# Banded attention maxima computed in 32-query by 157-key tiles instead of 64-query by 189-key tiles

## The chip, the cores and the metric

The kernel runs on one core of one Trainium2 chip. The metric is the device time of one launch in microseconds. The core has five engines that run their own instruction streams and meet at semaphores: PE (matmuls, with PEld for the loads of the stationary operand), DVE, ACT, POOL, and SP, which here only starts transfers. Matmuls write PSUM, which has eight banks of 512 fp32 words per partition; this kernel uses four of them as ring "d", three as ring "a", and one as "s".

## The reference, cut to what matters

The program is a stack of four residual blocks over 4 sequences of 512 tokens and 128 channels. The first block is a six-layer transformer with 16 heads of 8 channels, in which a query sees itself and the 125 keys before it:

```python
delta = q_pos - k_pos
valid = (delta >= 0) & (delta <= PAST_CTX)          # PAST_CTX = 125
for l in range(LAYERS):                             # 6
    q = (x @ Wq.T + bq).reshape(B, T, HEADS, HEAD_DIM)
    ...
    scores = jnp.einsum('bqhd,bkhd->bhqk', q, k) / jnp.sqrt(HEAD_DIM)
    scores = jnp.where(valid[None, None], scores, neg)
    attn = jax.nn.softmax(scores, axis=-1)
    o = jnp.einsum('bhqk,bkhd->bqhd', attn, v).reshape(B, T, C)
    ...
    x = _ln(x + o, ln1_g[l], ln1_b[l])
    ff = gelu(x @ W1[l].T + b1[l]) @ W2[l].T + b2[l]
    x = _ln(x + ff, ln2_g[l], ln2_b[l])
```

After it come a gated two-projection mixer, one causal 16-head attention, and a mixture of 3 of 8 experts. The change touches only the six-layer part.

## The kernel before, in words

The six layers times four sequences make 24 banded units, numbered u; four causal units follow. Everything is laid out on slots g: a unit starts every 16 slots, and each engine walks the slots in the same order and does in a slot what the tables of due times give it (`maxima_due`, `exps_due`, `sums_due` and others). So each engine has one fixed order of instructions, in which up to three neighbouring units are interleaved, and the semaphores only decide when each goes.

For a unit, scores are made twice. First come the **maxima** (softmax needs each query's largest score): PE writes scores with queries on partitions into two banks of ring "d", and DVE takes the largest along the free axis (`tensor_reduce`, L1008) into `mx`. `mx` is negated, split into two bf16 parts, turned by PE (L589), copied by ACT and sent by SP (L1499) into two spare rows of `qpack`. Then the **scores** proper (L430, L504, L511 into ring "a") come with the maximum subtracted by the matmul itself, ACT takes the exponential into `probs` (L802), and PE multiplies by the values into "s" (L530, fp32). The tail of a unit turns the sums (L601), normalises, projects (L622), adds and normalises (DVE L1099 to L1119, PE L632), and runs the hidden layer (PE L637, ACT L880, PE L647).

In bf16, 8 heads times 6 product parts and the two rows of maxima fit 64 partitions. So the 128x128 array is used as four quadrants of 64x64: `quarters()` goes over e (which half of the rows, and which of two banks) and h (which half of the output partitions), and four matmuls to the four quadrants run beside one another. "64*64" in a row of the profile is the stationary tile's rows and columns.

The maxima of one unit are 16 groups: couple 0 to 3 by tb 0 to 3, each group two blocks of 64 queries for four quadrants. tb 0 holds the first 128 queries and uses its own mask (L455, 258 columns) and 129 keys for each block. The others, tb 1 to 3, 12 groups for a unit and 288 in all, do this: `edges` (L430) writes the band mask into the outer 63 columns at either side of each 189-column block (the middle 63 are valid for all 64 queries) with `start=True`, 4 matmuls of 252 columns; then 8 matmuls (L464) of 189 columns add the scores, stationary 62 rows by 64 queries. DVE then reduces each of the two banks, 2 x 189 = 378 columns. `wait_maxima` makes PE wait until DVE has emptied the bank pair used two groups ago. `edges` also serves the scores proper, for ring "a".

Of the kernel before, what the change touches and what calls it, by code (L numbers as in the profile page):

```python
# [1 line left out]

# [43 lines left out]
KEYS = 576  # L46
SPAN = 189
EDGE = 63
HEADED = SEQ + 1
BLOCK = 2 * VW  # L50
NCHUNKS = 9
# [165 lines left out]
def whole_phase(nc, env):  # L217
# [63 lines left out]
    with ExitStack() as ctx:  # L281
        def sb(name, shape, dt=F32):
            return ctx.enter_context(nc.sbuf_tensor(name, shape, dt))
# [6 lines left out]

        ident, identb = sb("ident", [P, P]), sb("identb", [P, P], BF16)
        band, band_first = sb("band", [P, SPAN], BF16), sb("band_first", [P, 2, P + 1], BF16)
        bands = sb("bands", [P, SPAN + 2 * (P + 1)])
        max_row, minus_half, zero = sb("max_row", [P, 1]), sb("minus_half", [P, 2 * TILES]), sb("zero", [P, 1])
        
# [125 lines left out]
        def _(pe):  # L421
# [11 lines left out]
            def corner(bank, e, h, col, first, start):  # L433
                rows = slice(64 * e, 64 * e + 64)
                pe.matmul(bank[64 * h:64 * h + 64, col:col + 64], identb[rows, rows], band[rows, first:first + 64],
                          start=start, stop=False, skip_group_check=True)

            def wait_maxima(u, couple, tb):
                if needed(D.before("max", u, 2 * couple + 1, tb)):
                    pe.wait_ge(d_emptied, D.before("max", u, 2 * couple + 1, tb))  # L440
                if couple == 0 and tb == 0:
                    pe.wait_ge(q_packed, (u + 1) * PACKED)
                    pe.wait_ge(k_packed, (u + 1) * PACKED)
                    if u == 0:
                        pe.wait_ge(masks_ready, 3)
                return u % BUFS, [d_ps[D.bank("max", u, 2 * couple + e, tb)] for e in range(2)]

            def maxima(u, couple, tp):
                buf, banks = wait_maxima(u, couple, tp)
                for e, h in quarters():  # L450
                    rows = slice(64 * e, 64 * e + 64)
                    if tp:
                        edges(banks[e], e, h)
                    else:
                        pe.matmul(banks[e][64 * h:64 * h + 64, 0:2 * (P + 1)], identb[rows, rows],  # L455
                                  band_first[rows, :, :].rearrange("p t k -> p (t k)"),
                                  start=True, stop=False, skip_group_check=True)
                width = SPAN if tp else P + 1
                for n in range(2):
                    t = 2 * tp + n  # L460
                    k0 = 64 * t - 124 if tp else 0
                    for e, h in quarters():
                        rows, pair = slice(64 * e, 64 * e + BODY), PAIRS // 2 * h + couple
                        mm = pe.matmul(banks[e][64 * h:64 * h + 64, n * width:(n + 1) * width],  # L464
                                       qpack[rows, buf, pair * SEQ + 1 + 64 * t:pair * SEQ + 65 + 64 * t],
                                       kpack[rows, buf, pair, k0:k0 + width],
                                       start=False, stop=True, skip_group_check=True)
                        if n and (e, h) in ((0, 1), (1, 0)):
                            mm.then_inc(d_filled, 1)

            def causal_maxima(u, couple, tb):
# [263 lines left out]
            for g in range(TOTAL):  # L735
                for u, couple, tb in maxima_due(g):
                    if causal(u):
                        causal_maxima(u, couple, tb)
                    else:
                        maxima(u, couple, tb)  # L740
                for u, couple, b in exps_due(g):
                    scores(u, couple, b)
                for u in due(g, QP):
                    project(u, "q")
                for u in due(g, KP):
                    project(u, "k")
                for u in due(g, *VP):
                    project_v(u)
                for u in banded_due(g, VP[0] + 1):
                    project_last(u)  # L750
                for u in causal_due(g, PHASE):
                    project_phase(u)
                for half in range(2):
                    for u in due(g, MAX0 + 9 + 8 * half, MAX0 + 11 + 10 * half):
                        turn_parts(u, half)
                for u, group, b in sums_due(g):
                    weighted(u, group, b)
                for u in due(g, *TAIL):
                    turn_sums(u, 0)
                    turn_sums(u, 1)  # L760
                for u in due(g, TAIL[0] + CAT, TAIL[1] + CAT):
                    turn_heads(u)
                for u in banded_due(g, TAIL[0] + OUT):
# [24 lines left out]
                for b, r in experts_due(g, 0):  # L788
                    expert_hidden(b, r)
                for b, r in experts_due(g, 2):  # L790
                    expert_out(b, r)
# [188 lines left out]
        def _(dve):  # L980
# [17 lines left out]
            def maxima(u, v, tb):  # L998
# [5 lines left out]
                    for t, col in CAUSAL_TILES[tb]:  # L1004
                        red = dve.tensor_reduce(out[:, t:t + 1], bank[:, col:col + 64 * (t + 1)], AX.X, ALU.max)  # L1005
                else:
                    width = SPAN if tb else P + 1
                    red = dve.tensor_reduce(out[:, 2 * tb:2 * tb + 2],  # L1008
                                            bank[:, 0:2 * width].rearrange("p (t k) -> p t k", k=width), AX.X, ALU.max)
                red.then_inc(d_emptied, 1)  # L1010

            def parts(u, half):
# [219 lines left out]
            def masks():  # L1232
                dve.wait_ge(ident_loaded, 16)
                dve.wait_ge(band_loaded, 32)
                dve.tensor_copy(identb[:, :], ident[:, :]).then_inc(masks_ready, 1)
                dve.tensor_copy(band[:, :], bands[:, 0:SPAN]).then_inc(masks_ready, 1)
                dve.tensor_copy(band_first[:, :, :].rearrange("p t k -> p (t k)"), bands[:, SPAN:]
                                ).then_inc(masks_ready, 1)

# [402 lines left out]
```

## Time and profile before

| | |
|---|---|
| time, median of 3 runs | 1344.12 us (1343.77 to 1348.72) |
| time of the profiled execution | 1351.89 us |
| span of the profiled execution | 1350.1 us |
| busy: PE, DVE, ACT, POOL | 1058.2, 804.8, 779.0, 404.6 us |
| 24 banded units | from about 44 us to about 940 us of the span, one every 37 us or so |

The profiled execution is a run of its own, 0.6% above the median; durations are read from it and differences are carried over to the median. Busy time of an engine counts what it executes; a matmul's row counts from its start to its last result, so matmuls that run side by side or follow closely overlap.

### The profile page before, as it was taken

The page shows a single profiled execution, that of the slowest core. Times are in us where ns is not written, and L with a number is a line of the kernel's source. Part 1 is how long each engine was busy: PE and PEld are TensorE (multiplying, and loading weights), DVE is VectorE, ACT ScalarE, POOL GpSimd, SP SyncE. Part 2 cuts the span into 40 slices and gives each one's busy share as a digit, 9 for nine tenths or more (in the row PEclk, how much of TensorE's full clock was granted, in tenths as well). Part 3 has the DMA queues.
Part 4 walks back from the last instruction along what each step waited for, and adds up shares of the span by engine and source line. Part 5 has one row for each costly group of instructions (what it writes and reads, how often), then busy time and mean ns, then how long its engine had stood idle before and what let it go on. Part 6 is the DMA issues. An engine that isn't in the chain of part 4 may idle for free.

```text
span 1350.1 us, 46954 instructions
## 1 busy us (share of the span) xinstructions
PE 1058.2 (78%) x20080; PEld 730.1 (54%) x20080; DVE 804.8 (60%) x2451; ACT 779.0 (58%) x1419; POOL 404.6 (30%) x544
## 2 busy tenths in 40 slices
PE   1466989889898888987989889878656778887835
PEld 0244666666666666665666666656434434544524
DVE  2456667666666677765766666675477765543111
ACT  5144656666666665655666666666445657566532
POOL 4313233332223333322333232333445242202020
PEclk9777999999999999998999999988768879989968
DMA  4211212213211211231221321110201023010110
GB/s 130 47 50 50 50 50 50 51 50 85 47 41 39 79 39 46 50 85 50 50 51 50 85 47 41 41 34 3 48 2 48 7 45 96 10 49 10 48 55 8
DMA packets 72626, 64.79 MB, mean 48 GB/s; under 512 B 16226, under 2 KB 66914, under 8 KB 72418
## 3 DMA queue, kind: packets, MB, share of 16 engines
q1 hardware_dynamic: 72418, 61.78, 17.9%
q8 instruction: 159, 2.61, 0.8%
q14 instruction: 49, 0.40, 0.1%
HBM read 15.70 MB, written 1.05 MB: 12 GB/s over the span
## 4 chain that ended last, share of the span: by engine, by line
PE 44%; ACT 15%; DVE 14%; POOL 8%; issue 8%; SPq 7%; DMA 4%; POOLq 0%; ACTq 0%; DVEq 0%
PE s L530 5%; DVE mx L1008 4%; PE d L647 4%; PE a L511 4%; ACT probs L802 4%; SPq L1492 4%; PE d L730 3%; PE a L430 3%; DMA qpack<-mrows 3%; PE a L637 2%; PE a L719 2%; PE d L545 2%; PE d L430 2%; PE d L557 2%; SPq L1499 2%
## 5 line engine op out<-in xcount | busy, mean ns | idle before, releaser
L802 ACT ACTIVATE probs<-a 128x443 f32<-128x443 f32 (+2 forms) x736 | 358.3, 538 | 273.6 <-PE a L511 270.5
L1008 DVE TENSOR_REDUCE mx<-d 128x2 f32<-128x378 f32 (+1 forms) x768 | 346.8, 510 | 101.3 <-PE d L464 101.2
L530 PE MATMUL s<-probs,vals 128*32 128x189 f32 (+5 forms) x3968 | 191.4, 318 | 14.7 <-ACT probs L802 14.5
L530 PEld LDWEIGHTS s<-probs,vals 128*32 128x32 f32 x3968 | 122.2, 111 | 56.0 <-ACT probs L802 20.1
L511 PE MATMUL a<-qpack,kpack 64*64 64x189 bf16 (+4 forms) x3968 | 143.1, 243 | 0.0
L430 PE MATMUL d<-band,identb 64*64 64x252 bf16 x1152 | 89.5, 301 | 54.1 <-DVE mx L1008 44.4
L464 PE MATMUL d<-kpack,qpack 62*64 62x189 bf16 (+1 forms) x3072 | 128.3, 243 | 0.0
L430 PE MATMUL a<-band,identb 64*64 64x252 bf16 x1152 | 85.0, 285 | 47.3 <-DMA qpack<-mrows 32.0
L1005 DVE TENSOR_REDUCE mx<-d 128x1 f32<-128x512 f32 (+7 forms) x256 | 98.4, 447 | 30.5 <-PE d L479 30.3
L1334 POOL TENSOR_SCALAR veps<-mv 128x4 f32<-128x4 f32 x48 | 11.0, 228 | 327.4 <-DVE mv L1109 327.3
L637 PE MATMUL a<-xmid,w 128*128 128x512 f32 x192 | 94.5, 617 | 4.6 <-ACT hid L880 4.6
L647 PE MATMUL d<-w,hid 128*128 128x128 f32 x768 | 92.1, 278 | 0.0
L464 PEld LDWEIGHTS d<-kpack,qpack 62*64 62x64 bf16 x3072 | 90.9, 111 | 0.8
L430 PEld LDWEIGHTS d<-band,identb 64*64 64x64 bf16 x1152 | 33.2, 105 | 107.0 <-DVE mx L1008 65.1
L647 PEld LDWEIGHTS d<-w,hid 128*128 128x128 f32 x768 | 87.6, 192 | 3.0 <-issue 0.2
L1363 POOL TENSOR_SCALAR nveps<-nmv 128x4 f32<-128x4 f32 x36 | 8.3, 231 | 255.7 <-DVE nmv L1144 255.6
L511 PEld LDWEIGHTS a<-qpack,kpack 64*64 64x64 bf16 x3968 | 83.8, 111 | 0.9 <-issue 0.3
L1353 POOL TENSOR_TENSOR scaled<-ztok,rowt 128x512 f32<-128x512 f32 x48 | 60.9, 1268 | 50.9 <-DVE ztok L1119 50.9
L662 PE MATMUL a<-ident,xres 128*128 128x128 f32 x64 | 16.1, 400 | 68.2 <-ACT xres L890 36.7
L545 PE MATMUL d<-state,wqk 128*128 128x512 f32 x112 | 68.0, 693 | 1.6 <-ACT probs L802 0.9
L430 PEld LDWEIGHTS a<-band,identb 64*64 64x64 bf16 x1152 | 34.2, 107 | 64.5 <-issue 26.9
L1099 DVE TENSOR_TENSOR y<-d,xres 128x512 f32<-128x512 f32 x48 | 33.2, 691 | 58.0 <-PE d L647 52.8
(180 smaller groups left out, 1940.4 us busy)
## 6 DMA issues: line engine op xcount, KB each, us to landing
kpack<-kparts SPq DMA_DIRECT2D x168, 128.2 KB, 3.0
qpack<-qparts SPq DMA_DIRECT2D x168, 128.0 KB, 3.1
qpack<-mrows SPq DMA_DIRECT2D x224, 4.0 KB
w<-in_w SPq DMA_DIRECT2D x12, 256.0 KB, 3.9
w<-in_wa SPq DMA_DIRECT2D x12, 256.0 KB, 3.3
w<-in_wb SPq DMA_DIRECT2D x12, 256.0 KB, 3.5
rowt<-in_rowt SPq DMA_DIRECT2D x6, 384.0 KB, 3.4
stream<-in_x SPq DMA_DIRECT2D x4, 256.0 KB, 4.0
```

Source lines behind the costliest of these rows:

```text
L430: pe.matmul(out, identb[rows, rows], rhs.unsqueeze(1).to_broadcast([64, 2, 2, EDGE]), start=True, stop=False, skip_group_check=True)
L464: mm = pe.matmul(banks[e][64 * h:64 * h + 64, n * width:(n + 1) * width], qpack[rows, buf, pair * SEQ + 1 + 64 * t:pair * SEQ + 65 + 64 * ...
L511: mm = pe.matmul(banks[e][64 * h:64 * h + 64, col:col + w], kpack[rows, buf, pair, own + 64 * c:own + 64 * c + 64], qpack[rows, buf, first ...
L530: mm = pe.matmul(s_ps[32 * j:32 * j + 32, q0:q0 + w - skip], vals[:, u % 2, at:at + 32], probs[:, n % SETS, j, col + skip:col + w], start= ...
L545: pe.matmul(d_ps[D.bank(name, u)][:, :], wqk[:, weights_of(u), which * P:(which + 1) * P], state[:, u % BATCH, 1:HEADED], start=True, stop ...
L637: pe.matmul(a_ps[A.bank("hid", u, f)][:, :], w1[:, weights_of(u), f * P:(f + 1) * P], xmid[:, :], start=True, stop=True).then_inc(a_filled, 1)
L647: mm = pe.matmul(bank[:, i * P:(i + 1) * P], hid[:, u % 2, f, i * P:(i + 1) * P], w2[:, weights_of(u), f, :], start=(f == 0 and i == 0), s ...
L802: act.activation(probs[:, n % SETS, j, 0:width], a_ps[A.bank("exp", u, v, b)][:, 0:width], ACT.Exp, scale=SCALE).then_inc(a_emptied, 1)
L1005: red = dve.tensor_reduce(out[:, t:t + 1], bank[:, col:col + 64 * (t + 1)], AX.X, ALU.max)
L1008: red = dve.tensor_reduce(out[:, 2 * tb:2 * tb + 2], bank[:, 0:2 * width].rearrange("p (t k) -> p t k", k=width), AX.X, ALU.max)
L1353: pool.tensor_tensor(scaled[:, :, :], ztok[:, :, :], by.unsqueeze(1).to_broadcast([P, TILES, P]), ALU.mult).then_inc(scaled_ready, 1)
L1492: sp.dma_start(dest, parts_[:, n, :]).then_inc(packed, 16)
```

## The change: what it does

For tb 1 to 3, each block of 64 queries becomes two blocks of 32, and each sees 157 keys (32 + 125) instead of 189. The mask is written by `fringes`: the outer 31 columns at either side of a 157-column block, from a new tile `fringe`, still in the four quadrants of 64x64, 4 matmuls of 2 x 2 x 31 = 124 columns. Then 16 matmuls follow instead of 8: stationary 62 rows by 32 queries, moving 157 keys, output in 32 partitions at 64 h + 32 s. The two 32-query halves (s) lie above one another in partitions, in the same columns, so DVE reduces 2 x 157 = 314 columns for each bank. tb 0 keeps what it had, under the name `first_maxima`. DVE makes `fringe` at the start by four small copies. Lines of kernel.py move; L464 becomes L486 (small matmuls) and L470 (tb 0), the mask L430 becomes L445 for these groups.

```diff
+            def fringes(bank, e, h):
+                rows = slice(64 * e, 64 * e + 64)
+                out = bank[64 * h:64 * h + 64, 0:2 * STRIDE].rearrange("p (t a k) -> p t a k", a=2, k=WINDOW + 1)
+                pe.matmul(out[:, :, :, 0:FRINGE], identb[rows, rows],
+                          fringe[rows, :, 0:FRINGE].unsqueeze(1).to_broadcast([64, 2, 2, FRINGE]),
+                          start=True, stop=False, skip_group_check=True)
...
             def maxima(u, couple, tp):
                 buf, banks = wait_maxima(u, couple, tp)
                 for e, h in quarters():
...
-                width = SPAN if tp else P + 1
-                for n in range(2):
-                    t = 2 * tp + n
-                    k0 = 64 * t - 124 if tp else 0
+                    fringes(banks[e], e, h)
+                for n, s in itertools.product(range(2), range(2)):
+                    q0 = 128 * tp + 64 * n + 32 * s
                     for e, h in quarters():
                         rows, pair = slice(64 * e, 64 * e + BODY), PAIRS // 2 * h + couple
-                        mm = pe.matmul(banks[e][64 * h:64 * h + 64, n * width:(n + 1) * width],
-                                       qpack[rows, buf, pair * SEQ + 1 + 64 * t:pair * SEQ + 65 + 64 * t],
-                                       kpack[rows, buf, pair, k0:k0 + width],
+                        at = 64 * h + 32 * s
+                        mm = pe.matmul(banks[e][at:at + 32, n * STRIDE:n * STRIDE + NARROW],
+                                       qpack[rows, buf, pair * SEQ + 1 + q0:pair * SEQ + 33 + q0],
+                                       kpack[rows, buf, pair, q0 - 124:q0 - 124 + NARROW],
                                        start=False, stop=True, skip_group_check=True)
-                        if n and (e, h) in ((0, 1), (1, 0)):
+                        if n and s and (e, h) in ((0, 1), (1, 0)):
                             mm.then_inc(d_filled, 1)
...
-                    width = SPAN if tb else P + 1
+                    width, step = (NARROW, STRIDE) if tb else (P + 1, P + 1)
                     red = dve.tensor_reduce(out[:, 2 * tb:2 * tb + 2],
-                                            bank[:, 0:2 * width].rearrange("p (t k) -> p t k", k=width), AX.X, ALU.max)
+                                            bank[:, 0:2 * step].rearrange("p (t k) -> p t k", k=step)[:, :, 0:width],
+                                            AX.X, ALU.max)
```

PE's order of instructions, inside a banded unit where the scores proper (ring "a") stand behind a group of maxima (ring "d"). Before:

```order
L430 MATMUL d<-band,identb 64x2x2x63 x4
L464 MATMUL d<-kpack,qpack 64x189 x8
L430 MATMUL a<-band,identb 64x2x2x63 x4
L504 MATMUL a<-band,identb 64x129 x4
L511 MATMUL a<-qpack,kpack 64x189 x8
L511 MATMUL a<-qpack,kpack 64x129 x4
```

The same place of the changed kernel:

```order
L445 MATMUL d<-fringe,identb 64x4x31 x4
L486 MATMUL d<-kpack,qpack 32x157 x16
L434 MATMUL a<-band,identb 64x2x2x63 x4
L526 MATMUL a<-band,identb 64x129 x4
L533 MATMUL a<-qpack,kpack 64x189 x8
L533 MATMUL a<-qpack,kpack 64x129 x4
```

Nothing has changed places: the group of maxima has 20 matmuls instead of 12, with 32-column stationary tiles between neighbours that have 64.

PE's order some groups later in the same unit, where the products with the values (L530) stand behind a group. Before:

```order
L430 MATMUL d<-band,identb 64x2x2x63 x4
L464 MATMUL d<-kpack,qpack 64x189 x8
L530 MATMUL s<-probs,vals 32x189 x8
L530 MATMUL s<-probs,vals 32x1 x4
L430 MATMUL d<-band,identb 64x2x2x63 x4
L464 MATMUL d<-kpack,qpack 64x189 x8
L632 MATMUL a<-ident,ztok 128x128 x4
```

Of the changed kernel:

```order
L445 MATMUL d<-fringe,identb 64x4x31 x4
L486 MATMUL d<-kpack,qpack 32x157 x16
L552 MATMUL s<-probs,vals 32x189 x8
L552 MATMUL s<-probs,vals 32x1 x4
L445 MATMUL d<-fringe,identb 64x4x31 x4
L486 MATMUL d<-kpack,qpack 32x157 x16
L654 MATMUL a<-ident,ztok 128x128 x4
```

The order is again the same; here the neighbour behind the group had another tile shape than 64x64 before the change too. Of the 288 changed groups 194 have a 64x64 neighbour behind them and 94 another shape.

## Rows read from the trace of the kernel before

**Rows 1.** The page: the span, and busy time of each engine.
```profile
span 1350.1 us, 46954 instructions
PE 1058.2 (78%) x20080; PEld 730.1 (54%) x20080; DVE 804.8 (60%) x2451; ACT 779.0 (58%) x1419; POOL 404.6 (30%) x544
```

**Rows 2.** One stretch: PE, PEld, DVE, ACT, POOL busy us, PEclk, DMA share, GB/s.
```profile
450.00:550.00 100.00, 90.49 (x1892) 65.75 (x1896) 66.25 (x190) 63.82 (x114) 29.41 (x32) 0.98 0.23 56
```

**Rows 3.** Who waited for whom, 50 to 930 us: total us, times, longest.
```profile
PE d L430 <- DVE mx L1008: 43.6, 88, 3.9
PE a L430 <- DMA qpack<-mrows: 32.0, 19, 7.8
```

**Rows 4.** The chain that ended last: shares, 44 to 940 us; pieces of one unit.
```profile
by line: issue 8.9%; DVE mx L1008 6.8%; SPq L1492 5.9%; PE d L647 5.9%; PE s L530 5.6%; PE a L511 5.6%; ACT probs L802 5.1%; PE a L430 4.1%; DMA qpack<-mrows 4.0%; PE d L430 3.4%; ACT L880 3.2%; SPq L1499 3.1%; PE d L545 3.0%; PE d L464 2.8
...
526.70 0.23 PE d L430 x4
...
541.45 0.23 PE d L430 x4
```

**Rows 5.** Timeline, PE and DVE, 525 to 535 us: start us, us, instructions.
```profile
525.07 0.23 PE L589 MATMUL a<-identb,mparts 128*32 128x128 bf16 x1
525.09 0.36 PE L530 MATMUL s<-probs,vals 128*32 128x188 f32 x3
...
528.77 0.30 PE L430 MATMUL d<-band,identb 64*64 64x252 bf16 x4
528.88 0.69 DVE L1099 TENSOR_TENSOR y<-d,xres 128x512 f32<-128x512 f32 x1 [0.24 <-PE d L622]
528.90 0.33 PE L464 MATMUL d<-kpack,qpack 62*64 62x189 bf16 x8
529.07 0.28 PE L430 MATMUL a<-band,identb 64*64 64x252 bf16 x4
529.18 0.17 PE L504 MATMUL a<-band,identb 64*64 64x1 bf16 x4
529.21 0.34 PE L511 MATMUL a<-qpack,kpack 64*64 64x189 bf16 x12
529.48 1.07 PE L530 MATMUL s<-probs,vals 128*32 128x189 f32 x24
...
530.48 0.30 PE L455 MATMUL d<-band_first,identb 64*64 64x258 bf16 x4
...
530.81 1.64 DVE L1008 TENSOR_REDUCE mx<-d 128x2 f32<-128x378 f32 x4
...
531.84 0.30 PE L430 MATMUL d<-band,identb 64*64 64x252 bf16 x4 [0.63 <-DVE mx L1008]
531.97 0.33 PE L464 MATMUL d<-kpack,qpack 62*64 62x189 bf16 x8
532.24 0.89 PE L530 MATMUL s<-probs,vals 128*32 128x189 f32 x24
...
533.40 1.92 DVE L1008 TENSOR_REDUCE mx<-d 128x2 f32<-128x378 f32 x4
...
534.46 0.30 PE L430 MATMUL d<-band,identb 64*64 64x252 bf16 x4 [0.20 <-DVE mx L1008]
```

**Rows 6.** Groups by shape: count, busy us, mean ns, idle before.
```profile
L1008 DVE TENSOR_REDUCE mx<-d 128x2 f32<-128x378 f32 x576 | 280.1, 541 | 79.9 <-PE d L464 79.9
...
L464 PE MATMUL d<-kpack,qpack 62*64 62x189 bf16 x2304 | 99.7, 249 | 0.0
...
L1008 DVE TENSOR_REDUCE mx<-d 128x2 f32<-128x258 f32 x192 | 72.2, 418 | 21.4 <-PE d L464 21.2
...
L464 PE MATMUL d<-kpack,qpack 62*64 62x129 bf16 x768 | 28.6, 225 | 0.0
```

**Rows 7.** Timeline, 512 to 545 us: PE ahead of the scores of a unit.
```profile
517.58 0.30 PE L430 MATMUL d<-band,identb 64*64 64x252 bf16 x4 [0.20 <-DVE mx L1008]
...
519.26 0.30 PE L430 MATMUL a<-band,identb 64*64 64x252 bf16 x4 [1.21 <-DMA qpack<-mrows]
```

More of the change, by code:

```diff
@@ L1 @@
+import itertools
 from contextlib import ExitStack
@@ L48 @@
 EDGE = 63
+NARROW, FRINGE = 157, 31
+STRIDE = 2 * (WINDOW + 1)
 HEADED = SEQ + 1
@@ L292, in whole_phase @@
         band, band_first = sb("band", [P, SPAN], BF16), sb("band_first", [P, 2, P + 1], BF16)
+        fringe = sb("fringe", [P, 2, WINDOW + 1], BF16)
         bands = sb("bands", [P, SPAN + 2 * (P + 1)])
@@ L446, in wait_maxima, with first_maxima @@
                 return u % BUFS, [d_ps[D.bank("max", u, 2 * couple + e, tb)] for e in range(2)]
+            def first_maxima(u, couple):
+                buf, banks = wait_maxima(u, couple, 0)
+                width = P + 1
+                for e, h in quarters():
+                    rows = slice(64 * e, 64 * e + 64)
+                    pe.matmul(banks[e][64 * h:64 * h + 64, 0:2 * width], identb[rows, rows],
+                              band_first[rows, :, :].rearrange("p t k -> p (t k)"),
+                              start=True, stop=False, skip_group_check=True)
+                for t in range(2):
+                    for e, h in quarters():
+                        rows, pair = slice(64 * e, 64 * e + BODY), PAIRS // 2 * h + couple
+                        mm = pe.matmul(banks[e][64 * h:64 * h + 64, t * width:(t + 1) * width],
+                                       qpack[rows, buf, pair * SEQ + 1 + 64 * t:pair * SEQ + 65 + 64 * t],
+                                       kpack[rows, buf, pair, 0:width],
+                                       start=False, stop=True, skip_group_check=True)
+                        if t and (e, h) in ((0, 1), (1, 0)):
+                            mm.then_inc(d_filled, 1)
             def maxima(u, couple, tp):
@@ L450, in maxima @@
                 for e, h in quarters():
[L451 to L457, printed above, removed]
-                width = SPAN if tp else P + 1
-                for n in range(2):
-                    t = 2 * tp + n
-                    k0 = 64 * t - 124 if tp else 0
+                    fringes(banks[e], e, h)
+                for n, s in itertools.product(range(2), range(2)):
+                    q0 = 128 * tp + 64 * n + 32 * s
                     for e, h in quarters():
                         rows, pair = slice(64 * e, 64 * e + BODY), PAIRS // 2 * h + couple
-                        mm = pe.matmul(banks[e][64 * h:64 * h + 64, n * width:(n + 1) * width],
-                                       qpack[rows, buf, pair * SEQ + 1 + 64 * t:pair * SEQ + 65 + 64 * t],
-                                       kpack[rows, buf, pair, k0:k0 + width],
+                        at = 64 * h + 32 * s
+                        mm = pe.matmul(banks[e][at:at + 32, n * STRIDE:n * STRIDE + NARROW],
+                                       qpack[rows, buf, pair * SEQ + 1 + q0:pair * SEQ + 33 + q0],
+                                       kpack[rows, buf, pair, q0 - 124:q0 - 124 + NARROW],
                                        start=False, stop=True, skip_group_check=True)
-                        if n and (e, h) in ((0, 1), (1, 0)):
+                        if n and s and (e, h) in ((0, 1), (1, 0)):
                             mm.then_inc(d_filled, 1)
@@ L738, in _ @@
                         causal_maxima(u, couple, tb)
+                    elif tb == 0:
+                        first_maxima(u, couple)
                     else:
@@ L1236, in masks @@
                 dve.tensor_copy(band[:, :], bands[:, 0:SPAN]).then_inc(masks_ready, 1)
+                for r in range(0, P, 32):
+                    rows = slice(r, r + 32)
+                    dve.tensor_copy(fringe[rows, :, :].rearrange("p a k -> p (a k)")[:, 0:NARROW],
+                                    bands[rows, r % 64:r % 64 + NARROW])
                 dve.tensor_copy(band_first[:, :, :].rearrange("p t k -> p (t k)"), bands[:, SPAN:]
```

## The prediction

> **What bounds the kernel now.** I read the page first [rows 1]: PE is busy 78% of the span, DVE 60%. The split by stretch sharpens it: in 100 us of the banded units PE is busy 90 us and DVE 66 us, at a granted clock of 0.98 [rows 2], that is nearly all the time at the upper level of 2.4 GHz; so here PE is the bound, not DVE. The waits say how much of PE's remainder belongs to the maxima: between 50 and 930 us PE waits 43.6 us for DVE's reduces in 88 places, and 32.0 us in 19 places for the transfer of the maxima into `qpack` [rows 3]. The chain that ended last agrees: the reduces hold 6.8% of those 896 us (61 us), while the matmuls of the maxima, L430 and L464 on "d", hold 3.4% and 2.8% (56 us together) [rows 4]. The change makes the first smaller and alters the second; both sides are of one size, so the answer lies in what one group costs PE.
>
> **DVE's part.** A reduce of 378 columns takes 541 ns, one of 258 takes 418 ns [rows 6]: 123 ns for 120 columns, 1.02 ns a column. 314 columns instead of 378 save 64 x 1.02 = 66 ns each, 576 x 66 ns = 38 us of DVE's busy time. Four back to back hold DVE 1.92 us, so they start (1.92 - 0.54) / 3 = 0.46 us apart [rows 5], and that will be 0.40. The step between the two blocks becomes 252 words; the column count sets the price here, and I take nothing for it.
>
> **PE's part, one group, as it is.** The mask starts at 528.77, the scores at 528.90, the next group on "a" at 529.07 [rows 5]: 0.30 us from group to group. The eight matmuls of 189 columns are two sets of four quadrants, 0.17 us in all, 0.083 a set. Between L464 of 129 and of 189 columns lie 24 ns for 60 columns, 0.40 ns a column [rows 6], so 189 columns are 0.076 us: four quadrants run fully beside one another.
>
> **What a new tile shape costs.** This is the term that decides. Look at what follows a row and how its start stands to the row's end [rows 5]. L464 starts at 528.90 and lasts 0.33, to 529.23; the next 64x64 row starts at 529.07, 0.16 before that end. The same L464 at 531.97 lasts to 532.30, and L530, whose tile is 128x32, starts at 532.24, only 0.06 before the end: 0.27 us after L464's start instead of 0.17. L511 to L530 is the same (end 529.55, start 529.48, 0.07), and L530 to L455 back into 64x64 too (end 530.55, start 530.48, 0.07). It is not the change from bf16 to fp32: L589 is bf16, L530 behind it fp32, both 128x32, and they start 0.02 apart, at 525.07 and 525.09. So PE lets the old shape's work run nearly out before it starts another shape, 0.10 us later than otherwise. Behind such a start, or behind a wait, the first set also takes about 0.025 us longer to give way to the second (mask to scores 0.13 us at 528.77, though 252 columns need 0.40 x 252 = 0.10).
>
> Before, a whole group and most of its neighbours are 64x64. Now the mask is 64x64 and the small matmuls 64x32, so each of the 288 groups has a new change of shape inside, and 194 have a second one behind them; the other 94 had one there already.
>
> **One group afterwards.** The mask has 124 columns instead of 252, so it lasts 0.30 - 128 x 0.0004 = 0.25 us, and the small ones start 0.07 before that: 0.18 us after the mask, against 0.13 now. If all eight tiles of 64x32 run side by side, 16 matmuls are two sets of 157 columns, 0.065 us each: the second set starts 0.065 + 0.025 + 0.005 later, its last matmul 0.015 after its first, that one lasts 0.249 - 32 x 0.0004 = 0.236, and the neighbour starts 0.07 before its end. Sum: 0.18 + 0.095 + 0.015 + 0.166 = 0.456, and the neighbour's own first set pays the 0.025: 0.48 us instead of 0.30, **+0.18 us**. Where the neighbour had another shape already, the sum before is 0.13 + 0.27 = 0.40, now 0.456: +0.06. All groups together: 194 x 0.18 + 94 x 0.06 = 41 us more on PE's side, as much as DVE saves.
>
> No row shows 64x32 tiles side by side. The bounds: 24 matmuls of L530 on 128x32, half of them on each pass of fp32, finish in 1.07 us [rows 5] where one alone takes over 0.3, so four column tiles with four different moving operands do run together; and the quadrants show that two row halves do. Both together would be the sum above. If only four tiles run at a time, two more sets of 0.07 come in: +0.32 and +0.20 a group, 81 us in all. I take the first, because each half of it has its row.
>
> **The skill weighed against the trace.** L430, L504 and L511 on "a", 20 matmuls, go from 529.07 to 529.48 [rows 5], 0.41 us with the change of shape behind them. The Trainium skill, page "TensorE: Matmul & The Clock Gate", section on the 56 ns gap, says that start-to-start never drops below about 25 ns however small a matmul is. By that rule those 20 alone would need 0.50 us and the new group also 0.50, so +0.20 for a group where my sum has +0.18; the trace does not agree, since 20 fit into 0.41, and I go by the trace.
>
> **What of it reaches the end.** One unit takes 37 us. The chain of the unit at 519 us passes through the matmuls of the maxima on PE at 526.70, 534.46 and 541.45 [rows 4, 5], and half through one more, at 522.65, which stands in front of a short wait for ACT; each has a 64x64 neighbour: 3.4 x 0.18 = +0.6 us. The groups at 528.77, 531.84 and 533.05 are covered by DVE, which begins on `y` at 528.88 and, with its statistics and scaling between the reduces of 530.81 and 533.40, works through to 534.46, while PE waits 0.63 and 0.20 us for it [rows 5]; that cover ends at +0.28 a group. The four groups ahead of 519.26 are covered by the transfer of the maxima: PE waits 1.21 us there [rows 7], more than 4 x 0.18 = 0.72. In DVE's stretch 528.88 to 534.46 four reduces of 378 columns end before PE's wait does, so that stretch gets 4 x 0.066 = 0.26 us shorter. Net +0.34 us a unit, 24 x 0.34 = +8 us. In about five units no transfer is waited for (19 waits [rows 3]), and DVE's stretch ahead of the next unit sets the start; an estimate of eight reduces in it gives -0.5 us each time, -2 us. At the lower clock, mostly before 150 us, the terms on PE double, +2 us. The four new copies at the start lie in DVE's wait for the first projections and cost nothing; without that cover they would be less than four times the 0.42 us of a 258-column reduce [rows 6].
>
> The sum is +8 to +9 us on the profiled 1351.89 us; carried to the median of 1344.12: **1353 us**, 0.7% slower. A measurement of this kernel can tell about 0.5%, 6.7 us, from no change: 1337.4 to 1350.8 counts as the same.
>
> **The rivals.**
> 1. *The small tiles run four at a time.* For it: no row shows eight. Against: L530's column tiles. Price on the chain: 3.4 x 0.32 = 1.1 us, less 0.26, and the cover in DVE's stretch breaks (3 x 0.32 = 0.96 against 0.83 of PE's waiting): +0.95 us a unit, +22 us, 1366 us; with the transfer's cover broken as well (4 x 0.32 = 1.28 against 1.21) and less hidden than I count, up to 1378.
> 2. *DVE decides, and the kernel gets faster.* If the 43.6 us of PE's waits for the reduces are what the chain really hangs on, each of the 88 gets shorter by two or three reduces, 0.13 to 0.2 us: 12 to 17 us, while PE's additions vanish in the waits that remain. It decides once the chain meets PE's groups in fewer than 1.5 places a unit instead of 3.4 (1.5 x 0.18 = 0.26). That gives 1332 to 1337. Against: PE is 90% busy.
> 3. *No drain between 64x64 and 64x32.* Then a group is 124 + 2 x 157 columns instead of 252 + 2 x 189: 192 x 0.40 ns = 0.08 us less; 3.4 x 0.08 + 0.26 = 0.53 us a unit, -13 us, 1331 us. Against: every change of shape in the rows has it. The Trainium skill, page "TensorEngine Tiling (Array Packing)", section "Key Properties", says that changing the tiling mode drains TensorE, and the trace agrees for the shapes it has.
> 4. *Nothing measurable*: losses at the low end, gains at the high end, 1340 to 1349.
>
> **How the numbers follow.** Forecast (eight side by side, drain, 1347 to 1362): 0.56. Rival 1: 0.17. Rival 2: 0.12. Rival 3: 0.07. Rival 4: 0.08. Slower: 0.36 of the forecast's 0.56 lies above 1350.8, and rival 1: 0.53. Same: the forecast's other 0.20 and rival 4, less a little, 0.27. Faster: rivals 2 and 3, 0.20. The range reaches down to the middle of rival 2 and up to the top of rival 1: 1333 to 1378. Since both signs are in it, the likeliest case's own range is 1347 to 1362.
>
> **What would show it.** In the changed trace: reduces at about 475 ns; the small matmuls 0.18 us after their mask, eight of them starting within some 0.02 us and the next eight 0.09 later (rival 1: four and four, 0.07 apart); the neighbour 0.48 us after the mask; PE's waits for the reduces down from 43.6 us; more PE busy time in each 100 us. If the neighbour starts 0.22 us after the mask, rival 3 holds; if PE's groups are as priced and the time falls, my reading of the chain was wrong.

## The result, and the profile after

The changed kernel takes 1362.99 us (median of 4 runs, 1359.31 to 1375.17) against 1344.97 us for the kernel before, measured beside it: ratio 1.0145, 95% interval 1.0094 to 1.0197, so 0.9% to 2.0% slower. In a second series it took 1363.35 us against 1345.97: ratio 1.0114, interval 1.0096 to 1.0133. The forecast was 1353 us, the range 1333 to 1378. The profile below is of the longest of the four runs, 1375.17 us.

The page of the changed kernel, span and busy time, answers to [rows 1]:

```profile
span 1373.4 us, 51566 instructions
PE 1095.1 (80%) x22384; PEld 730.8 (53%) x22384; DVE 774.0 (56%) x2455; ACT 779.3 (57%) x1419; POOL 404.4 (29%) x544
```

PE has 37 us more work and 2304 more matmuls, DVE 31 us less; the span is 23 us longer (in the profile of the second series 1361.6 us, 11.5 us longer). Little of what left DVE came off the time; of what came to PE about half went into it.

The groups by shape, as [rows 6]; columns are count, busy us, mean ns, idle before:

```profile
L1032 DVE TENSOR_REDUCE mx<-d 128x2 f32<-128x314 f32 x576 | 241.6, 472 | 86.1 <-PE d L486 86.0
L486 PE MATMUL d<-kpack,qpack 62*32 62x157 bf16 x4608 | 98.5, 241 | 0.0
L445 PE MATMUL d<-fringe,identb 64*64 64x124 bf16 x1152 | 73.8, 246 | 33.8 <-DVE mx L1032 23.9 <-DVE otok L1108 7.6 <-DVE krest L1058 0.9
```

The reduce fell from 541 to 472 ns, 69 ns where 66 were forecast; the gap of the 252-word step costs nothing.

The timeline of one unit of the changed kernel, PE, DVE and POOL (start us, us, instructions), over the stretch that answers to [rows 5]. A row that begins with reduces of 314 columns can hold some of tb 0, with 258, too:

```profile
538.69 1.16 PE L644 MATMUL d<-wo,ocat 128*128 128x128 f32 x8
...
539.77 0.25 PE L445 MATMUL d<-fringe,identb 64*64 64x124 bf16 x4
539.88 0.69 DVE L1124 TENSOR_TENSOR y<-d,xres 128x512 f32<-128x512 f32 x1 [0.47 <-PE d L644]
539.96 0.33 PE L486 MATMUL d<-kpack,qpack 62*32 62x157 bf16 x16
540.22 0.30 PE L434 MATMUL a<-band,identb 64*64 64x252 bf16 x4
540.35 0.17 PE L526 MATMUL a<-band,identb 64*64 64x1 bf16 x4
...
541.81 1.51 DVE L1032 TENSOR_REDUCE mx<-d 128x2 f32<-128x314 f32 x4
...
542.30 1.04 POOL L1365 TENSOR_TENSOR rstd<-veps,minus_half 128x4 f32<-128x4 f32 x1
...
542.71 0.25 PE L445 MATMUL d<-fringe,identb 64*64 64x124 bf16 x4 [0.33 <-DVE mx L1032]
542.89 0.33 PE L486 MATMUL d<-kpack,qpack 62*32 62x157 bf16 x16
543.37 0.89 PE L552 MATMUL s<-probs,vals 128*32 128x189 f32 x24
543.38 1.12 DVE L1144 TENSOR_SCALAR ztok<-y,mv,rstd 128x128 f32<-128x128 f32 x4
...
544.41 2.43 DVE L1032 TENSOR_REDUCE mx<-d 128x2 f32<-128x314 f32 x6
...
545.33 0.25 PE L445 MATMUL d<-fringe,identb 64*64 64x124 bf16 x4
545.51 0.33 PE L486 MATMUL d<-kpack,qpack 62*32 62x157 bf16 x16
545.77 0.30 PE L434 MATMUL a<-band,identb 64*64 64x252 bf16 x4
...
548.42 2.74 PE L659 MATMUL a<-xmid,w 128*128 128x512 f32 x6
```

Two things are to be read here. First PE: the mask starts at 539.77, the small matmuls at 539.96, 0.18 to 0.19 us later, and the neighbour at 540.22; a group is 0.44 to 0.45 us, where [rows 5] has 0.30. Sixteen matmuls take no more than 0.26 us from their start to the neighbour's. In the trace's single records the first eight start within 24 ns of one another and the next eight 79 ns after the first: the eight tiles of 64x32 run side by side. And the neighbour starts 0.07 us before the row's end (539.96 + 0.33 = 540.29 against 540.22), as at every change of shape. The neighbour's own first set gives way after 0.13 us (540.22 to 540.35), where it took 0.11 before (529.07 to 529.18).

Second DVE: its first four reduces, two of 314 and two of 258 columns, now take 1.51 us instead of 1.64, but ztok, the scaling of the rows, starts at 543.38, 3.50 us after y. It waits for POOL's `rstd`, which ends at 542.30 + 1.04 = 543.34. The same two instructions of the kernel before:

```profile
531.29 1.04 POOL L1336 TENSOR_TENSOR rstd<-veps,minus_half 128x4 f32<-128x4 f32 x1
...
532.37 1.12 DVE L1119 TENSOR_SCALAR ztok<-y,mv,rstd 128x128 f32<-128x128 f32 x4
```

There too ztok starts 0.04 us behind the end of `rstd`, and 3.49 us after y (528.88 to 532.37). So what the first reduces save is waited away.

Who waited for whom, 50 to 930 us, answers to [rows 3]:

```profile
PE a L434 <- DMA qpack<-mrows: 36.9, 23, 7.0
PE d L445 <- DVE mx L1032: 21.4, 47, 3.7
PE s L552 <- ACT probs L826: 11.4, 30, 3.4
```

PE's waits for the reduces went from 88 to 47 and from 43.6 to 21.4 us. Of the 88, 42 were of about 0.63 us and 42 of 0.20 us. The first are down to some 0.3 us; the second are gone from the view, which leaves out what is under 0.15 us. Part of that time now goes into PE's own longer groups, and in 30 places, where there were 5 before, a wait for ACT's exponentials comes last in front of the products with the values.

To see where in a unit the time went I cut each of the 23 banded units that have a successor at four marks on PE: the first matmul of turning the sums (L601), of the output projection (L622), of the hidden layer (L637), of the second layer (L647), and the next unit's first mark. The table holds the medians over the units in us, each from starts in one profile; the last column is the unit's sum against before.

| kernel | sums to output | output to hidden | hidden to second | second to next sums | sum of the first three, against before |
|---|---|---|---|---|---|
| before | 6.77 | 9.70 | 7.88 | 11.14 | |
| changed | 7.10 | 9.73 | 8.04 | 11.47 | +0.52 |
| changed, second series | 7.11 | 9.73 | 8.04 | 11.35 | +0.53 |
| narrow, in 64x64 tiles | 6.61 | 9.49 | 7.80 | 11.23 | -0.45 |
| shape alone | 7.26 | 9.95 | 8.12 | 11.24 | +0.98 |
| reduce of 314 alone | 6.77 | 9.57 | 7.88 | 11.16 | -0.13 |
| mask in 64x32 too | 6.85 | 9.62 | 7.92 | 11.21 | +0.04 |
| reduce of 126 alone | 6.77 | 9.43 | 7.88 | 11.13 | -0.27 |
| hybrid | 6.77 | 9.57 | 7.88 | 11.40 | -0.13 |
| hybrid, mask in 64x32 | 6.77 | 9.57 | 7.88 | 11.21 | -0.13 |

In most units the first three stretches repeat to some 0.01 us, so a median shows a change of 0.03 us. The others are longer: units with a stretch at the lower granted clock (a first stretch then takes about 1 us more), and the first unit, the one near 600 us and the last two in every kernel. How many units fall to the lower clock differs from one execution to the next, and a median leaves them out. The fourth stretch ends with the transfer of the maxima and scatters by a microsecond from unit to unit.

### The profile page after: what moved, and what is told of

It reads as the page before. It is cut to its first block, busy times and chain, and to the rows that moved or that the text cites. A ratio compares the mean times of both kernels' runs of the same rounds, so it can differ in the third digit from the quotient of the medians.

```text
span 1373.4 us, 51566 instructions
## 1 busy us (share of the span) xinstructions
PE 1095.1 (80%) x22384; PEld 730.8 (53%) x22384; DVE 774.0 (56%) x2455; ACT 779.3 (57%) x1419; POOL 404.4 (29%) x544
## 4 chain that ended last, share of the span: by engine, by line
PE 49%; ACT 14%; DVE 9%; POOL 8%; SPq 8%; issue 7%; DMA 4%; POOLq 0%; ACTq 0%; DVEq 0%
PE s L552 7%; SPq L1521 5%; PE a L533 5%; ACT probs L826 4%; PE a L434 4%; PE d L669 4%; DMA qpack<-mrows 3%; PE d L752 3%; PE d L567 3%; PE d L486 3%; SPq L1528 3%; PE a L741 2%; PE d L579 2%; PE a L659 2%; PE d L445 2%
## 5 line engine op out<-in xcount | busy, mean ns | idle before, releaser
L1032 DVE TENSOR_REDUCE mx<-d 128x2 f32<-128x314 f32 (+1 forms) x768 | 308.1, 458 | 107.0 <-PE d L486 86.0
L552 PE MATMUL s<-probs,vals 128*32 128x189 f32 (+5 forms) x3968 | 194.6, 321 | 21.3 <-ACT probs L826 18.9
L533 PE MATMUL a<-qpack,kpack 64*64 64x189 bf16 (+4 forms) x3968 | 146.1, 247 | 0.0
L434 PE MATMUL a<-band,identb 64*64 64x252 bf16 x1152 | 89.0, 299 | 55.2 <-DMA qpack<-mrows 36.9
L445 PE MATMUL d<-fringe,identb 64*64 64x124 bf16 x1152 | 73.8, 246 | 33.8 <-DVE mx L1032 23.9
L486 PE MATMUL d<-kpack,qpack 62*32 62x157 bf16 x4608 | 98.5, 241 | 0.0
L445 PEld LDWEIGHTS d<-fringe,identb 64*64 64x64 bf16 x1152 | 33.3, 105 | 88.0 <-DVE mx L1032 45.2
L659 PEld LDWEIGHTS a<-xmid,w 128*128 128x128 f32 x192 | 35.5, 195 | 59.3 <-issue 29.8
```

What stands on the lines that cost most here:

```text
L434: pe.matmul(out, identb[rows, rows], rhs.unsqueeze(1).to_broadcast([64, 2, 2, EDGE]), start=True, stop=False, skip_group_check=True)
L445: pe.matmul(out[:, :, :, 0:FRINGE], identb[rows, rows], fringe[rows, :, 0:FRINGE].unsqueeze(1).to_broadcast([64, 2, 2, FRINGE]), start=Tru ...
L486: mm = pe.matmul(banks[e][at:at + 32, n * STRIDE:n * STRIDE + NARROW], qpack[rows, buf, pair * SEQ + 1 + q0:pair * SEQ + 33 + q0], kpack[r ...
L533: mm = pe.matmul(banks[e][64 * h:64 * h + 64, col:col + w], kpack[rows, buf, pair, own + 64 * c:own + 64 * c + 64], qpack[rows, buf, first ...
L552: mm = pe.matmul(s_ps[32 * j:32 * j + 32, q0:q0 + w - skip], vals[:, u % 2, at:at + 32], probs[:, n % SETS, j, col + skip:col + w], start= ...
L659: pe.matmul(a_ps[A.bank("hid", u, f)][:, :], w1[:, weights_of(u), f * P:(f + 1) * P], xmid[:, :], start=True, stop=True).then_inc(a_filled, 1)
```

## The experiments

The first four were measured in one series with the kernel before (its median 1348.27 us), the last four in a second (1345.97 us).

### Narrow, but in 64x64 tiles

```diff
-                for n, s in itertools.product(range(2), range(2)):
-                    q0 = 128 * tp + 64 * n + 32 * s
+                for n in range(2):
+                    q0 = 128 * tp + 64 * n
...
-                        mm = pe.matmul(banks[e][at:at + 32, n * STRIDE:n * STRIDE + NARROW],
-                                       qpack[rows, buf, pair * SEQ + 1 + q0:pair * SEQ + 33 + q0],
+                        mm = pe.matmul(banks[e][at:at + 64, n * STRIDE:n * STRIDE + NARROW],
+                                       qpack[rows, buf, pair * SEQ + 1 + q0:pair * SEQ + 65 + q0],
...
```

> The changed kernel with its small matmuls back in 64x64 tiles: 8 matmuls of 157 keys, mask of 124 columns, DVE 314 columns; nothing but the tile shape (and with it the count) differs from the changed kernel. It leaves out 32 of the 189 keys that a block of 64 queries can need, so the maxima are only nearly those of the reference. Theory (the loss is the wait at each change of tile shape): one group falls from 0.44 us to 0.30 - 0.08 = 0.22 us, four such groups of a unit are on the chain, and DVE's part is worth 0.14 us a unit: 24 x (4 x 0.08 + 0.14) = -11 us against before, about 1334 us. Rival (shape costs nothing, the loss has another cause, as the layout with a step of 252 words): it stays near 1363 us.

Measured: 1341.38 us against 1348.27, ratio 0.9952 (0.9930 to 0.9974). PE's timeline of it, one group and its neighbour:

```profile
523.87 0.25 PE L445 MATMUL d<-fringe,identb 64*64 64x124 bf16 x4
523.95 0.31 PE L486 MATMUL d<-kpack,qpack 62*64 62x157 bf16 x8
524.09 0.28 PE L434 MATMUL a<-band,identb 64*64 64x252 bf16 x4
```

The group is 0.22 us, as worked out. Same columns as the changed kernel, same DVE, only the tile is 64 wide, with half as many small matmuls: the loss is gone and a gain of 0.3% to 0.7% is there. The medians of the first three stretches give -0.45 us a unit, -11 us, as expected; the time is only 7 us shorter, and by the interval at most 9. In this profile, of the slowest of the twelve runs, seven units behind the first have their first stretch at the lower clock, where the profile before has four, and the three stretches summed over the 23 units are only 1.9 us shorter. That is how the rest can be lost; that it was lost so in the other runs isn't shown. Against the changed kernel the step is -22 to -26 us by the ratios, and 23 by the table (0.97 us a unit): the shape is the whole of the loss, once the run with the mask in 64x32 tiles has ruled out the number of matmuls.

### The shape alone

```diff
-                    for e, h in quarters():
-                        rows, pair = slice(64 * e, 64 * e + BODY), PAIRS // 2 * h + couple
-                        mm = pe.matmul(banks[e][64 * h:64 * h + 64, n * width:(n + 1) * width],
...
+                    step = 32 if tp else 64
+                    for s in range(0, 64, step):
+                        for e, h in quarters():
+                            rows, pair = slice(64 * e, 64 * e + BODY), PAIRS // 2 * h + couple
+                            first = pair * SEQ + 1 + 64 * t + s
+                            mm = pe.matmul(banks[e][64 * h + s:64 * h + s + step, n * width:(n + 1) * width],
...
```

> The kernel before with only the tile shape changed: maxima of tb 1 to 3 in 16 matmuls of 62x32 tiles, still 189 keys, mask of 252 columns, DVE 378 columns. It computes what before computes. Theory: mask to scores 0.23 us, scores to the neighbour 0.083 + 0.025 + 0.015 + 0.18 = 0.30, a group 0.53 us instead of 0.30, with the neighbour's 0.02 about +0.24; four groups a unit on the chain, nothing back from DVE: 24 x 4 x 0.24 = +23 us, about 1368 us, above the changed kernel. Rival (DVE's narrower reduce is worth what the prediction gave it, 0.26 us a unit): then this kernel is at least 24 x 0.26 + 24 x 4 x 0.06 = 12 us above the changed one, 1375 us or more.

Measured: 1372.57 us against 1348.27, ratio 1.0187 (1.0158 to 1.0216), +25 us where +23 were expected. The group in its timeline:

```profile
521.68 0.30 PE L430 MATMUL d<-band,identb 64*64 64x252 bf16 x4
521.91 0.36 PE L467 MATMUL d<-kpack,qpack 62*32 62x189 bf16 x16
522.20 0.30 PE L430 MATMUL a<-band,identb 64*64 64x252 bf16 x4
```

The neighbour comes 0.52 us after the mask, +0.22, and its own first set pays another 0.02: 0.24 a group. The unit's first three stretches are 0.98 us longer, four times that: 0.49 in the first with its two groups, 0.24 in each of the others. Four groups a unit on the chain was right. Against the changed kernel the table has 0.46 us a unit, 11 us; the ratios have 0.4% to 0.7%, 6 to 10 us, each ratio with 0.2% to 0.5% either way. The theory wants 0.46 a unit (4 x 0.08 for the columns, 0.14 for DVE), the rival 0.50. They are too close for this run to tell what DVE's narrower reduce is worth; the next one does.

### DVE's part alone

```diff
-                    width = SPAN if tb else P + 1
+                    width, step = (157, SPAN) if tb else (P + 1, P + 1)
...
```

> The kernel before with only DVE's reduce changed: it reads the first 157 of each block's 189 columns (the maxima of the latter queries leave out up to 32 keys). Theory (POOL's rstd sets the time of DVE's scaling, so only the two reduces behind it shorten the chain): 24 x 0.13 = -3 us, 1342 us, and the stretch from y to the scaling of the rows stays 3.49 us. Prediction's pricing: 24 x 0.26 = -6 us and more where DVE sets the start of the next unit. Rival 2 of the prediction: -12 to -17 us.

The reduce then takes the first 157 of each 189 columns.

Measured: 1342.85 us against 1348.27, ratio 0.9975 (0.9954 to 0.9995); -3.4 us by the ratio, with an interval of -6 to -1. Rival 2 of the prediction, -12 to -17 us, is outside it. That is the smaller price; the interval alone would still let the 6 us stand. The table settles it: only one stretch moves, by 0.13 us, which is two reduces and not four. POOL and DVE in its timeline:

```profile
510.30 0.69 DVE L1100 TENSOR_TENSOR y<-d,xres 128x512 f32<-128x512 f32 x1 [2.29 <-PE d L647]
...
512.72 1.04 POOL L1337 TENSOR_TENSOR rstd<-veps,minus_half 128x4 f32<-128x4 f32 x1
...
513.79 1.11 DVE L1120 TENSOR_SCALAR ztok<-y,mv,rstd 128x128 f32<-128x128 f32 x4
```

From y to ztok there are again 3.49 us, and ztok starts 0.03 us behind the end of `rstd` (512.72 + 1.04 = 513.76).

### The mask in 64x32 tiles too

```diff
...
-                rows = slice(64 * e, 64 * e + 64)
-                out = bank[64 * h:64 * h + 64, 0:2 * STRIDE].rearrange("p (t a k) -> p t a k", a=2, k=WINDOW + 1)
-                pe.matmul(out[:, :, :, 0:FRINGE], identb[rows, rows],
+                rows, cut = slice(64 * e, 64 * e + 64), slice(64 * e + 32 * s, 64 * e + 32 * s + 32)
+                at = 64 * h + 32 * s
+                out = bank[at:at + 32, 0:2 * STRIDE].rearrange("p (t a k) -> p t a k", a=2, k=WINDOW + 1)
+                pe.matmul(out[:, :, :, 0:FRINGE], identb[rows, cut],
...
```

> The changed kernel with the mask in 64x32 tiles too: 8 mask matmuls of 124 columns instead of 4, so 24 matmuls in a group, all of one shape; the change of shape inside the group goes. It computes what the changed kernel computes. Theory (changes of shape cost, the number of matmuls does not): mask to scores falls from 0.18 to about 0.09 us where another shape stood ahead anyway, as for three of the four groups on the chain; the fourth has a 64x64 neighbour ahead and pays there what it saves inside: 24 x 3 x 0.08 = -6 us against the changed kernel, about 1357 us. Rival (each further matmul costs issue time, some 0.02 us): 8 more matmuls in 4 groups on the chain, 24 x 4 x 0.16 = +15 us, 1378 us.

Measured: 1358.47 us against 1348.27, ratio 1.0088 (1.0059 to 1.0116), below the changed kernel's 1.0145 and 1.0114. Two groups of it, each with its neighbour:

```profile
520.43 0.25 PE L446 MATMUL d<-fringe,identb 64*32 64x124 bf16 x8 [0.51 <-DVE otok L1110]
520.50 0.32 PE L488 MATMUL d<-kpack,qpack 62*32 62x157 bf16 x16
520.75 0.30 PE L434 MATMUL a<-band,identb 64*64 64x252 bf16 x4
...
523.90 0.25 PE L446 MATMUL d<-fringe,identb 64*32 64x124 bf16 x8
523.97 0.32 PE L488 MATMUL d<-kpack,qpack 62*32 62x157 bf16 x16
524.22 0.30 PE L434 MATMUL a<-band,identb 64*64 64x252 bf16 x4
```

24 matmuls in 0.32 us, where 20 took 0.44: the number of matmuls costs nothing here, the change of shape between mask and scores cost 0.11 us. By the table 0.48 us a unit are won back, though, not the 0.24 expected: each of the four groups gained 0.12 us instead of 0.08, and all four did, not three. The fourth is the group behind the turned sums, with a 64x64 neighbour ahead of it (first stretch 6.85 against 7.10). Before it starts at 520.43 PE has waited 0.51 us for DVE's `otok` and has run empty. It starts 0.04 us behind the end of `otok` (519.96 + 0.43), no later than the same group does with the shape unchanged in the kernel before (0.06): the change of shape in front of it costs nothing. 0.48 us a unit would be 11 us; by the ratios it is 3.5 to 8. The median lies 10 to 12 us above before, while the first three stretches are level. The profile can't show where these microseconds are: it is of the fastest of the six runs (1353.93 us), the profile before of a slow one (1351.89), and between the two spans there are only 2.1 us, less than the 3.5 by which the fourth stretch's sum is longer (its mean is 11.78 us against 11.63). So the changes of shape inside the groups explain 4 to 8 of the 15 to 20 us lost; what keeps this kernel above before is open.

### DVE's part, three times as large

```diff
-                    width = SPAN if tb else P + 1
+                    width, step = (63, SPAN) if tb else (P + 1, P + 1)
...
-                                            bank[:, 0:2 * width].rearrange("p (t k) -> p t k", k=width), AX.X, ALU.max)
+                                            bank[:, 0:2 * step].rearrange("p (t k) -> p t k", k=step)[:, :, 63 * (tb > 0):63 * (tb > 0) + width],
+                                            AX.X, ALU.max)
```

> The kernel before with DVE reading only the middle 63 of each block's 189 columns, 126 instead of 378 in a reduce (so the maxima leave out most keys): 252 x 1.02 = 0.26 us less for each of 576 reduces, 148 us of DVE's work gone. Theory (DVE bounds only what lies behind its scaling of the rows, at most two reduces and 0.5 us a unit, and then the next wait, ACT's exponentials ahead of the values matmuls, stands there): the stretch from the output projection to the hidden layer falls by 0.2 to 0.5 us, the rest stays: 24 x 0.35 = -8 us, about 1338 us. Rival (DVE's four reduces in that stretch count in full, and its stretch ahead of the next unit too): 24 x 1.0 to 1.5 us, -25 us or more, 1323 us.

Measured: 1338.41 us against 1345.97, ratio 0.9946 (0.9925 to 0.9967), -7 us. The reduces of this kernel are busy 147 us less (132.9 against 280.1), DVE in all 128 us less (676.5 against 804.8). The timeline around the scaling, and the waits from 50 to 930 us:

```profile
519.76 0.69 DVE L1100 TENSOR_TENSOR y<-d,xres 128x512 f32<-128x512 f32 x1 [0.62 <-PE d L622]
...
523.25 1.12 DVE L1120 TENSOR_SCALAR ztok<-y,mv,rstd 128x128 f32<-128x128 f32 x4 [0.44 <-POOL rstd L1337]
```

```profile
PE s L530 <- ACT probs L802: 28.8, 46, 3.8
PE d L430 <- DVE mx L1008: 7.7, 6, 3.4
```

DVE now stands idle 0.44 us in front of ztok, and the releaser is named: POOL's rstd. ztok is again 3.49 us behind y. And PE now waits for the reduces in 6 places instead of 88, and for ACT in front of the values in 46 instead of 5. The stretch fell by 0.27 us although its last two reduces alone save 0.5. The rival's 25 us or more is out: the interval ends at -10.

### Hybrid: 32-query tiles only where PE waits anyway

```diff
+WIDE = ((0, 1), (0, 2), (1, 3), (2, 1))
...
+                    elif (couple, tb) in WIDE:
+                        wide_maxima(u, couple, tb)
...
```

> Same result as the reference: groups whose matmuls stand on the chain (couple and tb 0,1; 0,2; 1,3; 2,1) keep the 64-query tiles of before, the other eight groups of a unit take the 32-query tiles of the changed kernel. Theory (PE's extra time is covered in those eight by waits for DVE, ACT or the transfer, and DVE's gain of 0.13 us a unit stays): -3 us against before, 1344 us or a little less. Rival (any extra time on PE, 90% busy, ends up in the total): 8 of 12 groups pay 0.06 to 0.14 us: 24 x 0.9 = +20 us less DVE's 3, near 1362 us.

Measured: 1350.30 us against 1345.97, ratio 1.0022 (0.9996 to 1.0048). `wide_maxima` is the group of before, and DVE reduces those four with 378 columns. Against the changed kernel in the same series (1.0114) 12 of its 15 us are back, so the four named groups carry most of the loss, and the rival's 1362 us is out. The first three stretches are as with the reduce of 314 alone (-0.13 us a unit): the four narrow groups that stand in them cost nothing, the one at 528.77 among them. But the 1344 us or less of the expectation wasn't reached either: that would be a ratio below 0.999, and the interval starts at 0.9996. Against the reduce of 314 alone (0.9975) some 6 us are missing. In the profile the fourth stretch is longer, 11.40 us against 11.14, 1.7 us in sum; whether its four narrow groups cost that, or the run's scatter does, isn't shown.

### Hybrid with the mask in 64x32 tiles

The edit of the hybrid and the one of the mask in 64x32 tiles together.

> As the hybrid, with the mask of the eight narrow groups in 64x32 tiles too, as in the run with the mask in those tiles. Theory: the extra time in the covered groups is smaller, the chain doesn't see it: 1342 to 1344 us, the same as the hybrid within the noise. Rival (covered groups count after all): 3 to 8 us below the hybrid.

Measured: 1349.27 us against 1345.97, ratio 1.0015 (0.9993 to 1.0036): the same as the other hybrid, as expected, though not at the 1342 to 1344 us that were named, and not told apart from before. Neither hybrid beats the kernel before, and no run that computes what the reference computes does.

### The changed kernel again

> The changed kernel unaltered, on the same chip and in the same rounds as the hybrids, for a narrower interval: four groups a unit at +0.165 us less 0.13 us for DVE, +0.53 us a unit, 24 x 0.53 = +13 us, and what the lower granted clock adds, 2 to 6 us: +15 to +19 us against before.

Measured: 1363.35 us (1359.84 to 1364.44), ratio 1.0114 (1.0096 to 1.0133): +15.3 us by the ratio, inside the +15 to +19 expected. Against before its profile has +0.34, +0.03 and +0.16 us in the first three stretches, the same as the first profile. The mean granted clock of the changed kernel's nine runs is 0.911, of the 50 runs of the kernel before in the two series 0.919; what that is worth was only estimated.

## Why the prediction came out as it did

**The price of a group on PE: right.** +0.18 us was forecast where the neighbour is 64x64. The neighbour starts 0.44 us after the mask instead of 0.30, and pays 0.02 at its own first set: +0.165. Eight tiles run side by side, so rival 1 falls, although the time alone, 1363 us, lies as near to its 1366 as to anything: it is just above the forecast's own 1347 to 1362. The shape change between 64x64 and 64x32 costs what the others cost, so rival 3 falls. Rival 4's 1340 to 1349 us lie outside both intervals. The 0.50 us that the prediction set beside its own sum for the 20 matmuls of a group didn't come either: they took 0.44 us, and 24 in one shape 0.32.

A MATMUL behind another shape starts 0.07 us before the end of the row ahead, behind its own shape some 0.16 us before it. The Trainium skill, page "TensorEngine Tiling (Array Packing)", section "Key Properties", says: "Changing tiling mode (not just tile) drains the TensorE". The trace agrees, but for the last 0.07 us, and the ends of rows are modelled by the profile; the starts alone say the same, 0.27 us against 0.17. The two kernels that change only the shape, one way and the other, show it as the cause: +25 us by the ratio, and from the changed kernel to the narrow one in 64x64 tiles 22 to 26 us less.

**The count of groups on the chain: mis-sized, 3.4 where it is 4.** The group at 522.65 was counted half, since in that unit a wait for ACT stood behind it; but that was one of the units at the lower clock. In most units it starts when DVE has finished `otok`, and nothing covers it. One unit later, and over 50 to 930 us, the kernel before has:

```profile
558.03 0.30 PE L430 MATMUL d<-band,identb 64*64 64x252 bf16 x4 [0.51 <-DVE otok L1083]
```

```profile
PE d L430 <- DVE otok L1083: 8.7, 17, 0.5
```

There `otok` ends at 557.97 and the mask starts at 558.03. The first stretch grew by 0.33 us, two whole groups.

The group at 528.77, which the chain's listing holds too, was rightly left out: the hybrid has it narrow at no cost.

**DVE's part: mis-sized, 0.14 us a unit where 0.26 was forecast.** The step "four reduces of 378 columns end before PE's wait does, so that stretch gets 4 x 0.066 = 0.26 us shorter" failed. The two reduces ahead of ztok stand beside POOL's statistics and rstd, which end later once the reduces are shorter; only the two behind ztok count. The rows for it were there before the change: ztok starts the moment rstd is ready. I had taken DVE's being busy without a gap for its being the bound, and it was busy without a gap because its reduces fill the wait for POOL almost exactly. Rival 2 rests on the same reading, and the run with a third of the columns refutes it.

**What remains.** With both terms put right the sum is 4 x 0.165 - 0.14 = 0.52 us a unit, 12.5 us for 24, and the table's medians have just that. The forecast of +8 to +9 had 0.34. The measured difference is 15 to 20 us by the ratios. Part of the rest is in the units that a median leaves out: summed over 23 units the first three stretches are 14.9 us longer than before, in both profiles of the changed kernel, where 23 medians would be 12. That excess stands in stretches at the lower clock, the first unit's among them (+1.5 us instead of 0.5). That has the size and the place of the prediction's +2 us, but the count of such stretches scatters from run to run by as much, so it isn't shown to come from the change.

Beyond the sum the two profiles differ: the fourth stretch is 5.2 and 2.4 us longer (272.7 and 269.9 us in sum, before 267.5), the start-up 2.7 and 0.4 (first turned sums at 118.7 and 116.4 us, before 116.0), and what lies behind the banded units 0.6 us longer and 6.2 us shorter; the spans are 1373.4 and 1361.6 us. The fourth stretch ends with the transfer of the maxima, for which PE waits in 23 places instead of 19. The kernel with the shape alone, whose groups in it are each 0.22 us longer, has 267.9 us there. So its length isn't set by the groups of maxima, and what moves it is open.

**The -2 us for DVE's stretch ahead of the next unit** were not found: with the reduce of 314 alone the fourth stretch stays at 267.5 us in sum. **The cover by the transfer** held for the groups ahead of it, as the same 267.9 us of the shape alone shows, and **the cover by DVE** for those at 528.77, 531.84 and 533.05, as the hybrid's first three stretches show.

**What was covered stayed covered**: of 41 us forecast for PE as a whole (37 and 31 measured in busy time) the four groups a unit on the chain are 16 us, and less DVE's 3 that is the 12.5.

## What to carry to other kernels

Price a change of PE's tile shape like an instruction of its own: before making matmuls smaller, count the shape changes that they bring in on the path, and compare 0.1 us each with the columns saved. Within one shape the number of small matmuls was free here.

An engine that is busy without a gap need not be the bound. Look at what its next instruction would wait for if the ones ahead were shorter; here another engine's result was ready at just that moment, and half of the gain stopped there.

Where the same operation stands at many places of a periodic schedule, decide per place: the mix of both forms took back 12 of 15 us, though it gained nothing over the kernel before.

## What the runs showed of the hardware beyond that

Eight matmuls on eight tiles of 64x32, bf16, four column tiles with different moving operands in each row half, start within 24 ns and leave room for the next eight after 0.08 us for 157 columns. In front of a matmul group for which PE had already run empty, a shape change cost nothing: with the mask in 64x32 tiles the group that waits for `otok` starts 0.04 us behind it, against 0.06 in the kernel before. And a change of shape costs about 0.1 us whether rows and columns of the tile change (64x64 to 128x32: 0.27 us from start to start instead of 0.17) or only the columns (64x64 to 64x32, mask to scores: 0.18 us, in one shape 0.07).
